# A fused transformer block on one core: fourth head group normalised in halves, tile addresses kept in registers, value projection and expert output product re-cut

**Profiler page.** The page is one execution under the profiler, slowest core; times in us unless marked ns, Lnnn a source line. Parts: engine busy times, 40 slices in busy tenths (PEclk is TensorE's granted clock), DMA queues, the critical chain, the costliest instruction groups (busy, mean ns, idle before and its releaser), DMA issues.

```text
span 3053.9 us, 66599 instructions
## 1 busy us (share of the span) xinstructions
PE 2578.7 (84%) x20342; PEld 2057.5 (67%) x20342; DVE 2470.2 (81%) x8431; ACT 1961.5 (64%) x6799; POOL 1874.9 (61%) x1701
## 2 busy tenths in 40 slices
PE   2267878889889998999899989999899988998772
PEld 2255656677677776777677767777677767777661
DVE  8888888788788887888788888888888878887553
ACT  2056666667767776777677766777667766777420
POOL 1146665555676777777676766666666666666334
PEclk7579898999999999999899999999999999999865
DMA  9612222566376645665466625553455524552684
GB/s 353 241 40 87 87 85 94 191 210 218 121 228 199 204 152 168 201 220 183 157 200 210 197 86 196 174 166 120 151 183 185 173 97 152 188 184 89 211 272 120
DMA packets 295870, 518.81 MB, mean 170 GB/s; under 512 B 40736, under 2 KB 166224, under 8 KB 295136
## 3 DMA queue, kind: packets, MB, share of 16 engines
q1 hardware_dynamic: 279136, 480.97, 47.3%
q0 software_dynamic: 16384, 33.59, 3.5%
HBM read 323.79 MB, written 106.73 MB: 141 GB/s over the span
## 4 chain that ended last, share of the span: by engine, by line
PE 45%; DVE 18%; POOL 13%; ACT 8%; DMA 6%; SPq 5%; issue 4%; POOLq 0%; DVEq 0%; ACTq 0%
PE psum L859 9%; PE psum L833 7%; POOL arena L1422 7%; PE psum L939 6%; DMA arena<-arena 5%; PE psum L880 5%; POOL arena L1437 4%; ACT arena L1157 4%; PE psum L989 2%; SPq L625 2%; PE psum L882 2%; DVE arena L1736 2%; PE psum L928 2%; PE psum L999 1%; PE psum L990 1%
## 5 line engine op out<-in xcount | busy, mean ns | idle before, releaser
L1157 ACT ACTIVATE arena<-arena 128x128 f32<-128x128 f32 (+1 forms) x2048 | 902.0, 446 | 27.1 <-DVE arena L1757 27.1
L1422 POOL TENSOR_TENSOR arena<-arena 128x512 f32<-128x512 f32 (+1 forms) x512 | 748.7, 1482 | 198.5 <-DVE arena L1763 188.7
L1166 ACT COPY arena<-psum 128x512 f32<-128x512 f32 x768 | 432.9, 589 | 425.2 <-PE psum L859 423.4
L1437 POOL TENSOR_TENSOR arena<-arena 128x512 f32<-128x512 f32 x320 | 401.9, 1281 | 342.2 <-DMA arena<-arena 342.0
L859 PE MATMUL psum<-arena 128*128 128x128 f32 x3072 | 473.3, 291 | 148.7 <-POOL arena L1422 134.1
L859 PEld LDWEIGHTS psum<-arena 128*128 128x128 f32 x3072 | 360.1, 148 | 252.5 <-POOL arena L1422 173.5
L833 PE MATMUL psum<-arena 64*128 64x128 f32 (+1 forms) x4096 | 479.5, 358 | 59.6 <-DVE arena L1773 28.6
L1757 DVE CUSTOM_DVE_ANT_0 arena<-psum,arena 128x256 f32<-128x256 f32 x1024 | 429.8, 420 | 0.0
L1736 DVE TENSOR_TENSOR arena<-psum,arena 128x512 f32<-128x512 f32 x640 | 399.1, 682 | 37.0 <-PE psum L921 35.4
L1157 ACT ACTIVATION_READ_ACCUMULATOR arena<-arena 128x1 f32 x2048 | 390.6, 191 | 0.0
L833 PEld LDWEIGHTS psum<-arena 64*128 64x128 f32 x4096 | 303.1, 194 | 123.7 <-issue 56.2
(11 more groups left out here) (207 smaller groups left out, 5548.4 us busy)
## 6 DMA issues: line engine op xcount, KB each, us to landing
gu<-gu_kept SPq DMA_DIRECT2D x320, 512.0 KB
wd<-wd_kept SPq DMA_DIRECT2D x320, 256.0 KB
arena<-arena SPq DMA_DIRECT2D x128, 384.0 KB
arena<-arena SPq DMA_DIRECT2D x128, 256.0 KB
arena<-rows_in SPq DMA_DIRECT2D x320, 64.0 KB
rows_out<-arena SPq DMA_DIRECT2D x320, 64.0 KB
rows_in<-arena SPq DMA_DIRECT2D x34, 512.0 KB, 7.8
rows_out<-arena SPq DMA_DIRECT2D x34, 512.0 KB, 13.4
```

Of the source, the lines that this page charges most:

```text
L1157: ins = A.activation(a, a, ACT.Exp, bias=negmax[:, q, k:k + 1], scale=-1.0, accum_out=rowsum[:, q, k:k + 1])
L1166: A.copy(turned[:, 4 * P * i:4 * P * (i + 1)], psum[:, t_bank(key), :]).then_inc(sem("t_free"), 1)
L1422: ins = G.tensor_tensor(a, a, r[:, :, t:t + 1].broadcast_to([P, 4, P * (t + 1)]), ALU.mult)
L1437: G.tensor_tensor(keys_and_queries(it, u), keys_and_queries(it, u), turned_part[:, u, :], ALU.add) \
```

**Old kernel.**

| | before |
|---|---|
| median of three runs | 3057.74 us |
| the profiled execution, its own time | 3056.16 us |
| its span | 3053.9 us |
| TensorE matmuls busy, count | 2578.7 us (84%), 20342 |
| VectorE busy | 2470.2 us (81%), 8431 |
| ScalarE busy | 1961.5 us (64%), 6799 |
| GpSimd busy | 1874.9 us (61%), 1701 |
| mean granted TensorE clock | 0.928 |

**Computes.**

```python
for l in range(L):                                  # L = 4
    h = _rms(x, ln1_w[l])
    q, k, v = h @ wq[l], h @ wk[l], h @ wv[l]       # q, k then turned by cos and sin
    attn = softmax(q @ k.T / 8 + causal_bias)       # k, v shared by 4 heads each
    x = clip(x + (attn @ v) @ wo[l], -100, 100)
    h = _rms(x, ln2_w[l])
    topv, topi = top_k(softmax(h @ wr[l]), 2)       # of 8 experts
    x = clip(x + sum(comb[..., e:e+1] * ((silu(h @ wg[l, e]) * (h @ wu[l, e])) @ wd[l, e])
                     for e in range(8)), -100, 100)
```

**Change tried.**

- **Halves.** The fourth group of heads (q = 3) is inverted and normalised in two halves of two heads; the first half is done at the end of the iteration, ahead of the last two of the rope additions, the second where all four heads were done before.
- **Registers.** SyncE reads a tile's row and expert from the table once, at `fetch`, into one of five sets of registers, and `fetch_down` and `put_back` use them again. `put_back` is issued one step later (`k - 4`), the last two together. Where a block begins, `turn_halves` is issued ahead of `begin`.
- **Value projection.** Three fp32r products of high and low parts per token tile take the place of one fp32 product. The parts of `wv` of layers 1 to 3 are made together with those of `wqk` in the weight pieces, kept in DRAM and loaded from there. ScalarE's copy `hT` is gone, and VectorE makes `h_lo` from PSUM.
- **Expert output.** `down` multiplies the high part of the rows with high and low weights side by side (256 columns) and the low part with the high weights (128 columns): 8 matmuls for 12. ScalarE copies 512 columns in place of 256, and GpSimd adds the two halves (`add_y`) before they are stored.

```diff
...
-            row_reg = [sp.alloc_register(f"row_{j}") for j in range(2)]
-            expert_reg = [sp.alloc_register(f"expert_{j}") for j in range(2)]
+            KEPT = 5
+            row_reg = [[sp.alloc_register(f"row_{n}_{j}") for j in range(2)] for n in range(KEPT)]
+            expert_reg = [[sp.alloc_register(f"expert_{n}_{j}") for j in range(2)] for n in range(KEPT)]
 
             def tile_place(m, j):
 
                 table, i = (full_tiles, 2 * m + j) if m < FULL_PT else (other_tiles, 2 * (m - FULL_PT) + j)
-                sp.load([row_reg[j], expert_reg[j]], table[i:i + 1, 0:2])
-
-            def tile_rows(j):
-                return bass.ds(sp.snap(row_reg[j], min_val=0, max_val=ROWS - P), P)
-
-            def tile_weights(b, j):
-                return bass.ds(sp.snap(expert_reg[j], min_val=0, max_val=(L * NE - 1) * P), P)
+                sp.load([row_reg[m % KEPT][j], expert_reg[m % KEPT][j]], table[i:i + 1, 0:2])
+
+            def tile_rows(m, j):
+                return bass.ds(sp.snap(row_reg[m % KEPT][j], min_val=0, max_val=ROWS - P), P)
+
+            def tile_weights(m, j):
+                return bass.ds(sp.snap(expert_reg[m % KEPT][j], min_val=0, max_val=(L * NE - 1) * P), P)
...
                     t_is_full(sp, ("y", g - W_RING))
                 for j in range(2):
-                    tile_place(m, j)
-                    sp.dma_start(wd[:, g % W_RING, j, :].bitcast(F32), wd_kept[tile_weights(b, j), :]) \
+                    sp.dma_start(wd[:, g % W_RING, j, :].bitcast(F32), wd_kept[tile_weights(m, j), :]) \
                         .then_inc(sem(f"wd_in{g % W_RING}"), 16)
...
                     sp.wait_ge(sem("rows_back"), 64 * HB * (b - 1))
                 for j in range(2):
-                    tile_place(m, j)
                     if j == 0:
-                        t_was_read(sp, ("y", g))
-                    sp.dma_start(rows_out[b % 2][tile_rows(j), :], y_rows[:, g % Y_RING, j, :]) \
+                        sp.wait_ge(sem("y_added"), g + 1)
+                    sp.dma_start(rows_out[b % 2][tile_rows(m, j), :], y_parts[:, g % Y_RING, j, 0, :]) \
                         .then_inc(sem(f"y_rows_out{g % Y_RING}"), 16)
...
                     fetch_down(b, k - 1)
-                if k >= 3:
+                if k >= 4:
+                    put_back(b, k - 4)
+                if k == PT + 2:
                     put_back(b, k - 3)
...
+                    if p == 3 and it + 1 < NIT:
+                        turn_halves(it + 1, range(N_QK1))
                     if p == 3 and it % HB == HB - 1 and it > HB:
                         begin(it // HB)
-                    if p == 3 and it + 1 < NIT:
-                        turn_halves(it + 1, range(N_QK1))
...
             def project_v(it):
-                pe.wait_ge(sem("wv_in"), 16 * (it // B + 1))
+                if it == 0:
+                    pe.wait_ge(sem("wv_lo_ready"), 1)
+                at_least(pe, "wv_in", 32 * (it // B) + 16)
                 t_is_free(("v", it))
                 for t in range(ST):
-                    mm = T.matmul(psum[:, t_bank(("v", it)), t * 256:(t + 1) * 256], hT[:, t * P:(t + 1) * P], wv,
-                                  start=True, stop=True)
+                    o = psum[:, t_bank(("v", it)), t * 256:(t + 1) * 256]
+                    rows = slice(t * P, (t + 1) * P)
+                    T.matmul(o, h_hi[:, rows], wv_hi, start=True, stop=False)
+                    T.matmul(o, h_hi[:, rows], wv_lo, start=False, stop=False)
+                    mm = T.matmul(o, h_lo[:, rows], wv_hi, start=False, stop=True)
                 mm.then_inc(sem("t_full"), 1)
...
                 for j in range(2):
-                    o = psum[:, t_bank(("y", g)), j * P:(j + 1) * P]
+                    o = psum[:, t_bank(("y", g)), 2 * j * P:2 * (j + 1) * P]
+                    w = wd[:, g % W_RING, j, :].rearrange("p (k f n) -> p f k n", k=2, f=2)
                     for f in range(2):
                         hi, lo = (a[:, (2 * j + f) * P:(2 * j + f + 1) * P] for a in (hh_hi, hh_lo))
-                        w_h = wd[:, g % W_RING, j, f * P:(f + 1) * P]
-                        w_l = wd[:, g % W_RING, j, FF + f * P:FF + (f + 1) * P]
-                        T.matmul(o, hi, w_h, start=(f == 0), stop=False, skip_group_check=True)
-                        T.matmul(o, hi, w_l, start=False, stop=False, skip_group_check=True)
-                        mm = T.matmul(o, lo, w_h, start=False, stop=(f == 1), skip_group_check=True)
+                        T.matmul(o.rearrange("p (k n) -> p k n", k=2), hi, w[:, f], start=(f == 0), stop=False,
+                                 skip_group_check=True)
+                        mm = T.matmul(o[:, 0:P], lo, w[:, f, 0, :], start=False, stop=(f == 1), skip_group_check=True)
                 mm.then_inc(sem("t_full"), 1)
...
-                if heads[-1] == 3:
+                if heads[-1] == 3 or q == 3:
                     ins.then_inc(sem("exp_done"), 1)
...
-                A.mul(h_hi, psum[:, t_bank(("h", it)), 0:S], ln)
-                A.mul(hT, psum[:, t_bank(("h", it)), 0:S], ln).then_inc(sem("t_free"), 1)
+                A.mul(h_hi, psum[:, t_bank(("h", it)), 0:S], ln).then_inc(sem("t_free"), 1)
...
-                A.mul(y_rows[:, g % Y_RING, :, :].rearrange("p t c -> p (t c)"), psum[:, t_bank(("y", g)), 0:2 * P], 0.5) \
+                A.mul(y_parts[:, g % Y_RING].rearrange("p j k c -> p (j k c)"), psum[:, t_bank(("y", g)), :], 0.5) \
...
+            def add_y(g):
+
+                t_was_read(pool, ("y", g))
+                y = y_parts[:, g % Y_RING]
+                G.tensor_tensor(y[:, :, 0, :], y[:, :, 0, :], y[:, :, 1, :], ALU.add).then_inc(sem("y_added"), 1)
+
...
+            def add_ys(it, places):
+
+                for p in places:
+                    if (it, p) in half_steps:
+                        b, hs = half_steps[it, p]
+                        if hs % 2 == 1 and hs > 1:
+                            add_y(b * PT + hs // 2 - 1)
+
+            def normalise(it, q, heads=(0, 4)):
+                a, b = heads
+                pool.wait_ge(sem("rinv_ready"), 5 * it + q + (2 if (q, b) == (3, 4) else 1))
+                r = rinv[:, q, 2 * a:2 * b].rearrange("p (i t) -> p i t", t=2)
+                for t in range(2):
+                    cols = slice(0, P) if t == 0 else slice(P, 3 * P)
+                    pr = probs[:, q, a:b, cols]
+                    ins = G.tensor_tensor(pr, pr, r[:, :, t:t + 1].broadcast_to([P, b - a, P * (t + 1)]), ALU.mult)
+                if b == 4:
+                    ins.then_inc(sem("probs_ready"), 1)
+
+            def low_piece(it):
...
+            for it in range(-1, NIT + 1):
+                now, coming, old = 0 <= it < NIT, it + 1 < NIT, it >= 1
+                if old:
+                    normalise(it - 1, 3, (2, 4))
+                if it + 2 < B:
+                    norm_root(it + 2, 1)
+                if it >= 2:
+                    scatter(it - 2)
+                if coming:
+                    root(it + 1)
+                if now and it + 3 < B:
+                    norm_root(it + 3, 0)
+                add_ys(it, (0, 1))
+                if now:
+                    normalise(it, 0)
+                if old:
+                    root_routed(it - 1)
+                if now:
+                    normalise(it, 1)
+                    low_piece(it)
+                if B <= it + 2 < NIT and (it + 2) % HB != 0:
+                    gather(it + 2)
+                add_ys(it, (2, 3))
+                if coming:
+                    rope_adds(it + 1, range(N_QK1))
+                if it == -1:
+                    norm_root(it + 3, 0)
+                if now:
+                    normalise(it, 2)
+                add_ys(it, (4, 5, 6, 7))
+                if B <= it + 2 < NIT and (it + 2) % HB == 0:
+                    gather(it + 2)
+                if now:
+                    normalise(it, 3, (0, 2))
+                if coming:
+                    rope_adds(it + 1, range(N_QK1, N_QK))
+            scatter(NIT - 1)
+
+            for hs in range(placed, HS):
+                n = hs - placed
+                if hs % 2 == 1:
+                    add_y((NB - 1) * PT + hs // 2 - 1)
+                if n % 3 == 2 and n // 3 < HB:
+                    gather_last(n // 3)
+            for s in range(HB, B):
+                gather_last(s)
...
-                V.tensor_tensor(h_lo, hT, h_hi.bitcast(F32), ALU.subtract).then_inc(sem("h_lo_ready"), 1)
+                V.scalar_tensor_tensor(h_lo, psum[:, t_bank(("h", it)), 0:S], lnw[:, 0, it // B:it // B + 1],
+                                       h_hi.bitcast(F32), ALU.mult, ALU.subtract).then_inc(sem("h_lo_ready"), 1)
...
-            def invert(it, q):
-                dve.wait_ge(sem("exp_done"), 4 * it + q + 1)
-                V.reciprocal(rinv[:, q, :], rowsum[:, q, :]).then_inc(sem("rinv_ready"), 1)
+            def invert(it, q, heads=(0, 4)):
```

(97 more changed lines are left out.)

**Estimate beforehand.** The prediction took TensorE to set the pace: 3057.7 us, less 60 for its lighter work, less 45 for halves and block begin, plus 8 for GpSimd's additions, gives 2961 us, range 2905 to 3015.

**Effect.** The kernel now needs 3.1% more time.

The changed kernel takes 3150.66 us (median of 4 runs, 3145.37 to 3163.29) where the kernel before takes 3054.8 us (4 runs): 1.0313 times the time, 95% interval 1.0284 to 1.0341. It is 3.1% slower.

What follows compares the result with a forecast made beforehand.

Steps and rivals of the forecast that it cites:

- forecast as a gain: At a block's begin, swap now ahead of table reads and weight fetches; counted with the fourth group's halves as 45 us gained.
- charged 8 us: GpSimd's 160 additions, 104 us, and two short instructions per iteration go nearly all into idle time; cost 8 us.
- its 74 us count as 60: TensorE's shorter expert output (59 us) and value projection (15 us) count nearly in full, 60 us, some only uncovering waits.
- The premise: In one iteration of about 40 us TensorE idles only a few tenths of a microsecond, save where a block begins.
- its 59 us: Expert output in eight matmuls for 12: 0.92 us for 1.29, 0.37 us less per pair, 59 us over 160 pairs.
- counted within 45 us together with the begin: Halves shorten the fourth group's last step by about 1.3 us, cutting TensorE's 134.1 us behind normalise; 45 us with the begin.
- 15 for the value projection alone: Six fp32r matmuls take 0.72 us for 0.96: 0.24 us less over 64 iterations, 15 us.
- The strongest way to the other side: In-order GpSimd additions wait for ScalarE's copies: 104 plus 30 us on the chain, halves bring nothing, 3132 us; slower given 0.05.

**Why the prediction was wrong.**

The forecast was 2961 us, 94 us faster than the 3054.8 us before; the change made the kernel 96 us slower. Two changes of order in queues that work in order cost 95 us together: with both put back and everything else as changed, the kernel took 3055.8 us. What is left nearly cancels out: undoing the experts' output product and its additions on GpSimd gave another 51 us, undoing the halves took 33 back, and the kernel that then remains, with registers, later store and value projection alone, is 14 us below the one before.

**Main cause: the gathers after the last iteration, put between the additions, 60 to 72 us.** The forecast had no term for what follows the loop; it multiplied rows of one iteration by 64 or 160. Before the change GpSimd sent the gathers of eight sequences ahead of need; the change gives each its place behind an addition that waits for ScalarE's copy, while VectorE waits for the gather ahead of the work on which the next copy depends. This part grew from 258.4 to 315.6 us. With the first four gathers sent ahead again, and all additions kept, it took 255.2 us and the kernel 3078.5 us instead of 3150.7.

**The order at a block's begin: forecast as a gain, measured as a loss of 34 us.** The step said that the swap of the query and key halves stood behind a burst of table reads and weight fetches, and that sending it first would free TensorE. Before the change TensorE did lose 3.9 us in such an iteration behind GpSimd's rope additions and normalise, which came late because the swap landed late. But SyncE works in order, and the swap waits for VectorE's rope products: put first, it starts no sooner (10.9 us after the transposes of h in both kernels) and holds back fetches that wait for nothing. TensorE then stands for 6.8 us at the block's first rows, after which its granted clock is 0.50, the lower of its two levels, for 5 us (512-column matmuls follow one another at 0.43 us, for 0.23 at the upper level). With the fetches first again, all else as changed, the kernel took 3116.9 us; 24 of the 34 us lie in the six iterations behind a begin.

**The additions on GpSimd: charged 8 us, they cost 40.** The step said that 104 us of additions fall into time in which GpSimd waits anyway. Their length was about right (733 ns each, 117 us in all, forecast 650 and 104), and GpSimd's wait for the swap fell from 342.0 to 267.1 us. What the step missed is what the additions do to the engines beside it. With the additions cut to 8 of 128 columns, and each of their waits kept, the kernel fell from 3055.8 to 3015.7 us. Half of the difference between the two profiles lies in three iterations near the start (155.6 and 139.0 us), where VectorE's instructions between SBUF tensors took 21.3 us with whole additions and 10.3 us with short ones: a TENSOR_TENSOR of 128x256 2.00 us where it ran beside a product of GpSimd's normalise and 0.42 us where it started ahead of it. The instructions that are slow there do not meet an addition; they meet other work of GpSimd onto which the longer additions had moved them. The Trainium skill, page "SBUF — State Buffer", section "Who interferes with whom", states that VectorE instructions with two SBUF inputs contend with a GpSimd instruction that reads SBUF, as do those in a 2-port mode, and that the one that comes second is blocked for the whole of the other. These rows agree. So do the rope products, which read one input from PSUM: 128x512, they take 684 ns on average in iterations 11 to 14 before and 682 after the change. How an addition brings such a meeting about was not followed step by step, and between iterations 20 and 63 VectorE is busy for 1497.9 us before the change, without any addition, and for 1496.8 us after it.

**TensorE sets the pace, so its 74 us count as 60: the step that carried the sum, and it fell.** The matmuls did get shorter as computed (the expert output 0.87 us for 1.29, forecast 0.92; the value projection 0.82 for 0.96, forecast 0.72). Yet with the two orders put back, undoing the whole expert-output part made the kernel 51 us faster, not 59 slower: the wide product took 39 us of busy time from TensorE in 43 iterations, and its idle time there grew by 60, from 105 to 165 us. The premise, idle times of a few tenths of a microsecond in an iteration, fits the one that starts at 1539.5 us (0.5 us); over iterations 20 to 63 of the same trace TensorE is idle for 3.0 us in each, 129 us in all, and it holds 45% of the chain that ended last. What TensorE saves turned into waits for others; its transposes stood behind GpSimd's normalise for 147.2 us in the launch with the wide product and 116.3 us without it. With short additions the wide product still does not win (3015.7 us, against 3005.1 with the narrow one, a difference at the edge of the noise), so nothing of its 59 us is seen. Whether the wider copy on ScalarE or the additions' waits for it take them was not tried; with short additions the wait behind normalise is 148.1 us, as long as with whole ones.

**Halves: counted within 45 us together with the begin, measured at 33 alone, and not by the way that was forecast.** With group four in one piece, on top of the kernel that has the expert output and both orders undone, the time rose from 3005.1 to 3037.9 us, so the direction was right. The step said that the transposes would stand for less time behind normalise. They do not: between 1000 and 2757 us these waits are 62.9 us with the halves and 62.8 us without, fewer but longer. VectorE is busy for 22 us less with the halves in iterations 20 to 63, which points to the same meetings with GpSimd's normalise; it was not tested, and the cause of this gain stays open. Registers, later store and value projection give 14 us together (3037.9 against 3052.2 before), where the forecast had 15 for the value projection alone; they were not told apart.

The strongest way to the other side named in the forecast, all additions and 30 us of new waits on the chain, halves that bring nothing, and 3132 us, is near the measured 3150.7 us by luck: it gives the additions 134 us where they cost 40, and the greater part of the loss came from the order of entries at a block's begin and behind the loop, which it does not name.

**What to carry to other kernels.**

When an instruction with a wait enters an in-order queue, or two of its entries change places, ask of each entry behind it whether it was ready, and who waits for it; above all behind the last iteration, where no other work hides the wait. Work that is cheap on an idle GpSimd is to be priced on VectorE as well: look at what VectorE does between SBUF tensors, and which of GpSimd's instructions would then run beside it. And before work is taken from the busiest engine, sum its idle time over many iterations and look at its share of the chain that ended last: one iteration without gaps does not show that it sets the pace.

**What the runs showed of the hardware that was not expected.**

- A VectorE TENSOR_TENSOR of 128x256 between SBUF tensors takes 0.42 us alone or started ahead of a GpSimd product, and 2.00 us when it starts while GpSimd multiplies in SBUF (products of 128x1024 that take 1.91 us on average there); the rope products, with one input from PSUM, do not change (684 and 682 ns).
- After TensorE stood for 6.80 us, 16 score matmuls took 2.94 us, and the 512-column ones behind them followed each other at 0.43 us, until 1535 us, at a granted clock of 0.50; later they follow at 0.23 us, at 1.00. The mean granted clock of the whole span went from 0.928 to 0.91 with this and the other gaps of the changed kernel.
- In a row, a 256-column fp32r matmul and the 128-column one behind it take 0.23 us together, two of 128 columns 0.22: here the second half of the columns is nearly free.
